# A hand-ordered schedule of Strassen-like products: alternating PSUM banks, two value groups ahead of the first product, one pair moved from slot 27 to slot 28

### What is the reference?

```python
gate_v = top2_gates(x @ sel_v_w.T)            # 8 heads x 8 experts
gate_o = top2_gates(x @ sel_o_w.T)
q, k = x @ q_w.T, x @ k_w.T                   # 8 heads x 128
v = einsum('bshep,bshe->bhsp', x @ v_w, gate_v)
ctx = softmax(q k^T / sqrt(128)) v
out = einsum('bshep,hepd->bsd', ctx[..., None, :] * gate_o[..., None], o_w)
```

### What was edited?

In every pair the products are issued in the order of the table (before, A22 came ahead of S4 in pair 1, directly after S3). The first product A11 of pair 0 stands after two value groups more, counted from "gated", than before; the second "gated" group and A12 move with it. The sums are formed in two steps: S1 and S2 together, and S3 and S4 together some steps later (before, all four in one go in the order S1, S3, S2, S4). Pair 1 of slot 26 (m = NSL - 6), which stood in slot 27 but for its last two products, stands wholly in steps 0 to 5 of slot 28. The keys of slot 27's products are set anew (their last three fall in slot 29, before two did). The difference T4 moves behind A22.

```diff
-COMB = {"S1": 1, "S3": 2, "S2": 3, "S4": 4}
+COMB = {"S1": 1, "S2": 2, "S3": 3, "S4": 4}
 
     if m == NSL - 5:
-        at = {"n": 2.0, "g0": 7.0, "s0": 7.1, "g1": 9.2, "s1": 12.0}
+        at = {"n": 2.0, "g0": 7.0, "s0": 7.1, "t0": 8.9, "g1": 9.3, "s1": 12.5, "t1": 13.95}
         p0 = (7.2, 8.0, 8.8, 9.6, 10.4, 11.2, 12.1)
-        p1 = (12.4, 13.0, 13.8, 14.6, 15.4, 17.0, 16.2)
+        p1 = (13.0, 13.9, 14.8, 15.7, 16.6, 17.5, 18.4)
     else:
-        at = {"n": 1.0, "g0": 4.8, "s0": 5.4, "g1": 6.2, "s1": 10.6}
-        p0 = (5.9, 6.6, 7.5, 8.4, 9.3, 10.3, 11.2)
-        p1 = (11.8, 12.6, 13.6, 14.5, 15.4, 17.2, 16.3)
+        at = {"n": 1.0, "g0": 4.3, "s0": 5.0, "t0": 7.6, "g1": 6.8, "s1": 10.9, "t1": 13.1}
+        p0 = (6.7, 7.5, 8.3, 9.1, 9.9, 10.7, 11.5)
+        p1 = (12.2, 13.0, 13.9, 14.8, 15.7, 16.6, 17.5)
+        if m == NSL - 6:
+            p1 = (16.1, 17.0, 17.9, 18.8, 19.7, 20.6, 21.5)
-    items = [(at["n"], ("norm", m), 0), (at["g0"], ("gated", m, 0), 0), (at["s0"], ("comb", m, 0), 0),
-             (at["g1"], ("gated", m, 1), 0), (at["s1"], ("comb", m, 1), 0)]
+    items = [(at["n"], ("norm", m), 0), (at["g0"], ("gated", m, 0), 0), (at["s0"], ("comb", m, 0, "S1"), 0),
+             (at["s0"], ("comb", m, 0, "S2"), 0), (at["t0"], ("comb", m, 0, "S3"), 0),
+             (at["t0"], ("comb", m, 0, "S4"), 0),
+             (at["g1"], ("gated", m, 1), 0), (at["s1"], ("comb", m, 1, "S1"), 0),
+             (at["s1"], ("comb", m, 1, "S2"), 0), (at["t1"], ("comb", m, 1, "S3"), 0),
+             (at["t1"], ("comb", m, 1, "S4"), 0)]
...
-        return [(0.0, ("diff", h, "T2"), 0), (0.7, ("diff", h, "T4"), 0), (2.0, ("diff", h, "T3"), 0)]
+        return [(0.0, ("diff", h, "T2"), 0), (1.7, ("diff", h, "T4"), 0), (2.4, ("diff", h, "T3"), 0)]
...
-            def combine_tokens(f, m, pair):
+            def combine_tokens(f, m, pair, name):
+                a, b, op = {"S1": ("A21", "A22", ALU.add), "S2": ("S1", "A11", ALU.subtract),
+                            "S3": ("A11", "A21", ALU.subtract), "S4": ("A12", "S2", ALU.subtract)}[name]
                 dve.wait_ge(S.gctx, SL(f, m) * 4 + 2 * pair + 2)
-                first = (SEV(f, m) * 2 + pair) * 4
-                for name, a, b, op in (("S1", "A21", "A22", ALU.add), ("S3", "A11", "A21", ALU.subtract),
-                                       ("S2", "S1", "A11", ALU.subtract), ("S4", "A12", "S2", ALU.subtract)):
...
+                if m > 1 or pair:
+                    dve.wait_ge(S.o_ps, OC(f, ("w", *before_pair(m, pair), LAST_OF[name])))
+                for source in (a, b):
+                    if source in COMB:
+                        dve.wait_ge(S.comb, (SEV(f, m) * 2 + pair) * 4 + COMB[source])
+                S.comb.on(v.tensor_tensor(tokens_part(name, pair), tokens_part(a, pair), tokens_part(b, pair), op))
```

More of the change, by code:

```diff
@@ L1601, in group @@
                 elif g[0] == "comb":
-                    combine_tokens(f, g[1], g[2])
+                    combine_tokens(f, g[1], g[2], g[3])
                 elif g[0] == "diff":
```

### Where does the old version spend its time?

How to read it: one execution, slowest core, us unless ns; L and a number is a source line. 1 busy time by engine, 2 the same in 40 slices (tenths; PEclk the granted TensorE clock), 3 DMA queues, 4 the chain that set the end, 5 groups by cost and what they waited for, 6 DMA issues and landing times.

```text
span 2851.2 us, 52122 instructions; the slowest of 8 cores (2840.0 to 2851.2 us)
## 1 busy us (share of the span) xinstructions
PE 2692.0 (94%) x16294; PEld 1405.0 (49%) x16612; DVE 2000.6 (70%) x4728; ACT 871.6 (31%) x1492; POOL 399.8 (14%) x666
## 2 busy tenths in 40 slices
PE   6999999999999999898999899999999999999989
PEld 5444444444444444444665444444444444444444
DVE  5876767676767677556776587676767676767654
ACT  4122222222222222345663412222222222222232
POOL 2311111111111110120201031111111111111010
PEclk8999999999999999999999999999999999999999
DMA  9153334342424241382413434333333343423134
GB/s 180 25 96 59 60 60 68 64 71 60 71 44 71 59 69 34 73 127 40 46 16 42 80 48 81 70 61 65 50 63 66 62 71 62 69 51 60 34 76 152
DMA packets 215336, 189.37 MB, mean 66 GB/s; under 512 B 129440, under 2 KB 202656, under 8 KB 206880
## 3 DMA queue, kind: packets, MB, share of 16 engines
q0 software_dynamic: 132224, 84.98, 24.6%
q10 hardware_dynamic: 10720, 70.03, 6.8%
q1 hardware_dynamic: 72128, 31.02, 4.8%
HBM read 245.47 MB, written 8.91 MB: 89 GB/s over the span
## 4 chain that ended last, share of the span: by engine, by line
PE 84%; DVE 6%; issue 4%; DMA 3%; ACT 2%; SPq 0%; DVEq 0%; POOL 0%; another core or an unknown queue 0%; ACTq 0%; POOLq 0%
PE psp L809 69%; PE pbt L809 7%; PE psb L809 7%; DVE X L1572 1%; DVE ARN L1517 1%; DVE VACC L1493 1%; DMA QKW<-fq_t 1%; DMA ARN<-fv 1%; DMA X<-x 0%; DVE ARN L1729 0%; ACT QH L1320 0%; DMA WB<-fv 0%; DMA CTXF<-GOTM 0%; DVE VACC L1490 0%; DVE QH L1476 0%
## 5 line engine op out<-in xcount | busy, mean ns | idle before, releaser
L1572 DVE TENSOR_TENSOR X<-psp,X 128x512 f32<-128x512 f32 x756 | 514.3, 687 | 195.5 <-PE psp L809 189.6
L1258 ACT ACTIVATE EXPT<-psb 128x512 bf16<-128x512 f32 x512 | 304.0, 597 | 972.6 <-PE psb L809 806.6
L1258 ACT ACTIVATE CTXH<-psb 128x512 bf16<-128x512 f32 x512 | 305.6, 599 | 741.4 <-PE psb L809 674.6
L1493 DVE SCALAR_TENSOR_TENSOR VACC<-psp,GTM,VACC 128x128 f32<-128x128 f32 x1536 | 440.6, 343 | 126.3 <-PE psp L809 121.4
L809 PE MATMUL psp<-WA,XN 128*128 128x512 bf16 (+1 forms) x2021 | 415.7, 352 | 3.1 <-DVE X L1561 0.7
L809 PE MATMUL psp<-WB,XN 128*128 128x512 bf16 x1255 | 298.9, 379 | 1.7
L809 PE MATMUL psp<-ARN,XN 128*128 128x512 bf16 x1260 | 298.1, 379 | 2.1 <-DVE VACC L1493 0.6
L809 PEld LDWEIGHTS psp<-WA,XN 128*128 128x128 bf16 x2048 | 199.5, 98 | 177.5 <-issue 2.3
L1490 DVE TENSOR_SCALAR VACC<-psp,GTM 128x128 f32<-128x128 f32 x512 | 155.6, 345 | 146.3 <-PE psp L809 141.0
L809 PE MATMUL psp<-XN,QKW 128*128 128x512 bf16 x982 | 239.0, 380 | 2.4 <-issue 0.2
L809 PE MATMUL psp<-WDF,SCR 128*128 128x512 bf16 x837 | 218.5, 382 | 6.7 <-DVE X L1572 5.2
(11 more groups left out here) (179 smaller groups left out, 3282.3 us busy)
## 6 DMA issues: line engine op xcount, KB each, us to landing
ARN<-gsc ACTq DMA_DIRECT2D x64, 1024.0 KB, 5.1
WA<-fv POOLq DMA_DIRECT2D x96, 128.0 KB, 3.5
WB<-fo POOLq DMA_DIRECT2D x96, 128.0 KB, 3.5
ARN<-fo POOLq DMA_DIRECT2D x96, 128.0 KB, 3.4
ARN<-fv POOLq DMA_DIRECT2D x80, 128.0 KB, 3.2
WB<-fv POOLq DMA_DIRECT2D x80, 128.0 KB, 3.0
WA<-fo POOLq DMA_DIRECT2D x64, 128.0 KB, 3.2
y<-X SPq DMA_DIRECT2D x15, 512.0 KB, 3.3
```

Source lines behind the costliest of these rows:

```text
L1258: S.es.on(act.e.activation(ES(r), BS[r % 2], AF.Exp, scale=SCALE_FFN))
L1493: S.vacc.on(v.scalar_tensor_tensor(acc, part, gcol, acc, ALU.mult, ALU.add))
L1572: S.o_ev.on(v.tensor_tensor(x, PSB[BANK["w", m, pair, chain]], x, ALU.add))
```

### What were the times without the change?

| | us |
|---|---|
| median of 3 runs (lowest to highest) | 2849.79 (2848.78 to 2851.23) |
| the profiled execution, its own time | 2853.07 |
| its span (first to last instruction, slowest core, core 4) | 2851.2 |
| spans of the 8 cores | 2840.0 to 2851.2 |
| mean granted TensorE clock of the cores | 0.988 to 0.991 |

### What was predicted before the run?

PE, busy 94%, was taken to bound the kernel, so only pauses and low-clock matmuls could give. 58 us (woven slots) plus 13 (slots 27 to 29) made 71: 2853.1 to 2782 profiled, 2779 as median; range 2768 to 2804.

### Faster or slower?

New time over old: 0.9729, so faster.

The changed kernel takes 2771.9 and 2773.9 us in two of its four runs, against 2848.8 to 2851.3 before; ratio 0.9729, 95% interval 0.9705 to 0.9752. (The median of all four, 2794.1, holds two runs in which the cores of one die showed a mean clock of 0.87 and 0.97, which the comparison leaves out.) The profiled execution took 2771.9 of its own, 81 us less than the one before; its slowest core is core 2. The forecast was 2779, with 2768 to 2804 as range, and a gain of 71 us.

A forecast was written before the change was run, and what follows sets the result against it.

The forecast's parts named there:

- the term of 58 us: Woven slots, both ffns: 64.0 us of A22, A11 and S2 pauses go, less small new waits; net 58 us.
- S3 in the fourth slot: Pair 0, fourth slots: S3 waits for S2's addition, 0.25 us lost in each of 7 slots per ffn, 1.7 us.
- The tie of S3 and A22 in pair 0: First and second slots of a head: DVE's S3 addition barely in time for A22; 0.1 us at some 13 pairs per ffn.
- Slot 27: Slot 27 loses five products of pair 1, its last steps going at ACT's pace: 3.8 us won per ffn.
- The rest: From slot 28's first score product to slot 29's first whole output group: 35.0 against 37.8 us, 2.8 won per ffn.
- the term of 13.2: End of both ffns, slots 27 to 29: 6.6 us won per ffn, 13.2 in all; bounds 2 and 9 per ffn.
- With a short pause I count on the full 2.4 GHz: Slot 28: pause before A11 shrinks from 4.7 to about 1.6 us, so the clock stays full; otherwise 6 us less gain.
- 1.4 for the slow matmuls: Slot 28, behind the pause of ACT's making: matmuls at the lower clock cost 1.4 us, as before.
- The pause itself: Slot 28, before step 9's score: exponentials wait behind the gates' broadcast; the pause of 3.02 grows to 3.5 to 4 us.
- The bank wait that comes back elsewhere: Rival, woven slots: DVE one addition behind at the ties, 24 us lost in all, 2803 us; chance 0.14.
- Slot 28 did not give nothing: Rival denied here: slot 28's fixed chain grows as slot 27 shrinks, only woven slots gain, 2792 us; chance 0.09.
- The gates' broadcast: Rival, every slot: later second "gated" pair holds ACT's exponentials, pausing PE 1.9 us in 52 slots, 2878 us; chance 0.04.

The follow-up runs named there:

- e1: Changed kernel with A22 ahead of S4 again in pair 1, all else as changed: 2816.0 us, ratio 0.989 to the kernel before.
- e2: Changed kernel with "gated" and pair 0 (A11) at their old, earlier keys: 2801 us, ratio 0.9821 to the kernel before.
- e5: Changed kernel with only the second "gated" pair moved up in slot 28, behind A11's addition: 2762.4 us, ratio 0.9686 to the kernel before.
- e3: Changed kernel with pair 1 of slot 26 back in slot 27: 2785.9 us, ratio 0.9767 to the kernel before.
- e0: The changed kernel itself, no edit, measured again beside the follow-up runs: 2769.9 us, ratio 0.9712 to the kernel before.
- e7: Changed kernel with normalising and both "gated" pairs of slot 27's context moved up in slot 28: 2758.3 us, ratio 0.9674 to the kernel before.
- e9: e7 with pair 1 of slot 26 back in slot 27: 2764.0 us, ratio 0.9684 to the kernel before.

### Why was the prediction right, and where it was off?

**The woven slots.** The mechanism was as forecast. A22 lost all of its pauses, A11 all of its, and e1 and e2 bring back each alone. The size was short: the term of 58 us measured some 69. From the first woven group (130.91 before, 127.90 now) to slot 28's first score product the gain is 1044.5 - 1006.2 = 38.3 us, within 0.1 on all eight cores; slot 27's shortening is 3.9 of it and the woven slots 34.4. The piece from slot 29's first output group to slot 28 of the second ffn gives 38.5 once more, with slot 27's 3.9 in it: 34.4 + 34.6 = 69. The mis-sized term is the price of a pause: I summed the listed idle time (64 us), and each pause costs 0.16 more. Five heads before list 25.3 us in 35 pauses, 5.1 per head, which makes 6.2 with the overlap; measured are 5.7 (five heads before, 758.8 us, three after, 438.2). Of the 0.5 between, 0.28 is the tie that follows, and the rest no row shows.

**The ties.** S3 in the fourth slot, charged at 0.25 in each of 7 slots per ffn, came at 0.28, though no idle time is listed. PE's and DVE's timeline:

```profile
685.06 0.42 DVE L1542 TENSOR_TENSOR SC<-ARN 128x512 bf16<-128x512 bf16 x1
685.39 0.42 DVE L1542 TENSOR_TENSOR SC<-ARN,SCR 128x512 bf16<-128x512 bf16 x1
685.42 1.03 PE L815 MATMUL psp<-WDF,SCR 128*128 128x512 bf16 x4
...
685.73 1.52 DVE L1577 TENSOR_TENSOR X<-psp,X 128x512 f32<-128x512 f32 x2
686.56 1.02 PE L815 MATMUL psp<-WB,SC 128*128 128x512 bf16 x4
```

S1 starts at 685.42 and S3 would follow 0.86 later, at 686.28; it starts at 686.56, behind S2's addition, with the two sums ahead of that. The tie of S3 and A22 in pair 0, charged at 0.1, costs nothing that can be seen.

**Slots 27 to 29.** Slot 27 gave 3.9, forecast 3.8. The rest was forecast at 2.8 per ffn; it gave 2.1 in the second and lost 1.4 in the first, so the term of 13.2 measured 8.5 on the slowest cores of the two executions. By the medians of the eight cores the rest gave 0.3 and 2.5, and the term 10.6. Part by part (to A11, to step 9's score, to slot 29, to the first output group) 10.9, 7.1, 11.4 and 5.6 were forecast; the second ffn took 11.1, 7.1, 11.7 and 6.1, the first 11.7, 8.8, 12.8 and 6.0. Two steps of mine failed in the first, on this core. "With a short pause I count on the full 2.4 GHz" did not hold for the pause of 2.00: behind it the clock stood at 0.57 in the mean. It did hold on the other seven cores, at 1.36 in the second ffn and at 1.44 in e5. And "1.4 for the slow matmuls" behind ACT's pause was too little there, as products of S1 and S3 both ran at 1.91. The pause itself was forecast at 3.5 to 4 and is 3.69. In both ffns the first output group still waits for DVE's gating, 1.18 and 1.31 us, where I had put it 0.1 behind that gating without a pause. Against the kernel without the hold, e3 makes the term 16, more than 13.2. Both readings stand: the first compares one execution with the old arrangement, the second many with the new.

**What is left of the 81 us.** 3.0 lie ahead of the first woven slot, where nothing was changed, and belong to the comparison of two executions on two cores: the group that starts at 130.91 and 127.90 starts between 124.7 and 130.9 on the eight cores before, and between 124.9 and 128.9 now. 69 + 8.5 + 3.0 and 0.7 at the end make 81.

**The rivals.** The bank wait that comes back elsewhere did so only as the tie above. Slot 28 did not give nothing. The gates' broadcast stopped nothing in the woven slots, where no pause of ACT's making is listed, but it is the cause of the 3.69: e5 moved only the "gated" pair and the pause fell to 0.85.

### What carries over to other kernels?

Products that accumulate in one bank and are evicted between should not follow each other directly; work that stands between them anyway covers the eviction. Time saved ahead of a group that waits for another engine can in part be spent waiting there (26 us gained alone, with A11's pauses 6 us longer), so the order of both is judged together. In a stretch with few matmuls, order the evicting engine by what another engine's queue waits for: twelve microseconds lay in three keys. And look at a reading on a second core before a conclusion hangs on it: a missing record made a pause of 3.69 look like 4.07, and a lower clock behind a pause of 2.00 was one core's of eight.

### What did the runs show of the hardware?

A pause costs more than is listed, by the overlap that the profile draws at the end of the matmul before it: 0.16 us each here (0.38 drawn, 0.22 between starts). A pause of 0.28 can thus be listed as none. The granted clock fell behind pauses of 2.00 (0.57), 4.50 (four matmuls in 1.86) and 4.71 us (0.50), and not behind 1.36, 1.44 and 1.63 (e0, core 7). Over all cores of the runs here, the four matmuls of A11 took 1.86 or more behind each of 48 pauses of 4.34 us and longer, and 1.02 behind every one up to 1.91. Between, the length alone does not tell: the clock fell at 2.00, 2.20 and 2.93 and did not at 2.22, 2.33 and 2.87. The Trainium skill ("TensorE: Matmul & The Clock Gate", section "HAM oscillation — how this bites in real kernels") has idle gaps throttle the array and kernels without them stay warm; at the two ends the traces agree, e7's 1.00 through slot 28 above all, and for the six pauses between, the measurement decides. Transposing by DMA took 2.6 us from issue to use in e9 and 5.0 before, in the same slot.
